# A two-layer graph network: setup with x in eight parts and first factors from spread scores, one block with the flag ahead of the last halves, and eight checks moved to ScalarE

### What is the reference?

```python
def _L0_gnn_ref(h, adj, W, a):
    Wh = h @ W
    s1 = Wh @ a[:F_out, 0]
    s2 = Wh @ a[F_out:, 0]
    e = jax.nn.leaky_relu(s1[:, None] + s2[None, :], negative_slope=0.2)
    e = jnp.where(adj > 0, e, NEG_BIG)
    return jax.nn.elu(jax.nn.softmax(e, axis=1) @ Wh)
def _L1_gnn_ref(input, adjacencyMatrix, W):
    d_inv_sqrt = jnp.sum(adjacencyMatrix, axis=1) ** (-0.5)
    A_norm = adjacencyMatrix * d_inv_sqrt[:, None] * d_inv_sqrt[None, :]
    return (A_norm @ input) @ W.T
x = _layernorm(x + _L0_gnn_ref(x, adj, L0_W, L0_a))
x = _layernorm(x + _L1_gnn_ref(x, adj, L1_W))
```

### What was edited?

x is loaded in eight parts instead of four, all from SyncE, while the identity and the weights are loaded from ScalarE's queue; eight matmuls on a constant run ahead of the first transpose. The attention vector is loaded as two rows and transposed on TensorE. The first row of factors comes from one product with a broadcast weight column, which gives the first scores already spread over all partitions, and an exponential over them, in place of four broadcast matmuls after the exponential. The first adjacency transposes stand ahead of the matmul that spreads the largest score, and the scaling of the features is cut into parts of 4, 4, 8, 8 and 8 tiles. In super 0 the tile 2 of each chunk, and in the last super the tiles 1 and 3 of its last two chunks, are checked by counting on ScalarE in layer 0, so that 60 late checks are left of 68. The flag is made ahead of the last two halves, and the general path stands in the same block, behind a load of the flag on each engine.

The core of the diff (the general path's own code is the same apart from what is shown; the blank lines and the order of the two functions are left out):

```diff
-SCALED = 8
-X_LOADS = 4
+SCALED = (0, 4, 8, 16, 24, 32)
+WARM = 8
...
+        def needed(eng):
+            eng.wait_ge(flag_set, 1)
+            return eng.value_load(flag[0:1, 0:1], min_val=0, max_val=1) != 0
+        def all_idle(eng):
+            eng.drain().then_inc(idle, 1)
+            eng.wait_ge(idle, 5)
+        def sync(sp):
+            flagged = needed(sp)
+            sp.wait_ge(last_st, 32)
+            with sp.If(flagged):
+                all_idle(sp)
...
         def dve_early(u, c):
-            first, last = isinstance(u, int) and u == 0, isinstance(u, int) and u == U - 1
-            if first:
-                return (0,)
-            return tuple(a for a in (0, 2) if a not in act_early(u, c))
+            if isinstance(u, int) and u == U - 1:
+                return (0, 2)
+            return (0,)
         def act_early(u, c):
-            return () if isinstance(u, int) and u in (0, U - 1) else (2,)
+            if isinstance(u, int) and u == U - 1:
+                return (1, 3) if c >= CH // 2 else ()
+            return (2,)
+        def zeros_at(u, c, a):
+            return a // 2 * 2 + c % 2 if u == U - 1 else c
...
-            return (30, 32, 34, 42, 50, 58, 64, 68)[w]
+            return (30, 33, 37, 44, 52, 60, 60, 60)[w]
...
+                sp.wait_ge(zeros_counted, zeros_until(u - 1, c + CH - SLOTS))
...
-            sp.dma_start(eye[:], ident).then_inc(eye_in, 16)
-            for q in range(X_LOADS):
-                supers = slice(q * U // X_LOADS, (q + 1) * U // X_LOADS)
-                sp.dma_start(x_sb[:, supers.start * TILES:supers.stop * TILES].rearrange("p (u a) f -> p u a f", a=TILES),
-                             x_v[supers].rearrange("u p a f -> p u a f")).then_inc(x_in[q], 16)
-                if q == 0:
-                    sp.dma_start(w0[:, 0:F], w_gat).then_inc(w0_in, 16)
-                    sp.dma_start(w1, w_gcn).then_inc(w0_in, 16)
-                    with nc.allow_non_contiguous_dma(reason="the attention vector is tiny"):
-                        sp.dma_start(a_sb, a_gat.rearrange("(k p) o -> p (k o)", p=P)).then_inc(w0_in, 16)
+            for g in range(U):
+                sp.dma_start(x_sb[:, g * TILES:(g + 1) * TILES, :], x_v[g]).then_inc(x_in[g], 16)
...
+            for last in range(w, U):
+                x1_again(last)
             for half in range(2):
                 sp.wait_ge(o_ready, U + half)
                 sp.dma_start(at(out_v, U - 1)[:, half_tiles[half].start:half_tiles[half].stop],
                              blk[:, 3, half_rows[half]].rearrange("p (a f) -> p a f", f=F)).then_inc(last_st, 16)
-            sp.wait_ge(last_st, 32)
+            general.sync(sp)
...
+            pe.wait_ge(warm_set, 1)
+            for n in range(WARM):
+                pe.matmul(tb[:, 1, 0:P], blk[:, 0, 0:P], blk[:, 0, 0:P], start=True, stop=True)
             pe.wait_ge(eye_in, 16)
             turn_x(0)
-            pe.wait_ge(w0_in, 48)
-            pe.transpose(tb[:, 0, 0:P], w0[:, 0:F], eye[:])
-            pe.transpose(tb[:, 0, P:2 * P], w1, eye[:]).then_inc(w0T_ready, 1)
+            pe.wait_ge(w0_in, 16)
+            pe.transpose(tb[:, 0, 0:P], w0[:, 0:F], eye[:]).then_inc(w0T_ready, 1)
+            pe.wait_ge(a_in, 16)
+            pe.transpose(tb[:, 1, 0:2], a_rows, eye[0:2, 0:2]).then_inc(a_ready, 1)
             turn_x(1)
-            pe.wait_ge(w0T_sb, 1)
-            pe.matmul(tb[:, 1, 0:2], w0T, a_sb, start=True, stop=True).then_inc(wa_ready, 1)
+            pe.wait_ge(w0T_sb, 2)
+            pe.matmul(tb[:, 1, P:P + 2], w0T, a_sb, start=True, stop=True).then_inc(wa_ready, 1)
+            turn_x(2)
             pe.wait_ge(wa_sb, 1)
             features(0)
-            for q in range(2, X_LOADS):
-                turn_x(q)
-                features(q - 1)
-            features(X_LOADS - 1)
+            for g in range(3, U):
+                turn_x(g)
+                features(g - 2)
+            features(U - 2)
+            pe.wait_ge(w1_in, 16)
+            pe.transpose(tb[:, 0, P:2 * P], w1, eye[:]).then_inc(w1T_ready, 1)
+            pe.wait_ge(xT_dve, U // 2)
+            pe.matmul(tb[:, 3, :], w0[:, F:F + 1].to_broadcast([P, P]), xT[:, 0:TILES, :].rearrange("p a n -> p (a n)"),
+                      start=True, stop=True).then_inc(s1_ready, 1)
+            features(U - 1)
             pe.wait_ge(smax_col, 2)
-            pe.transpose(tb[0:2, 0, 0:P], smax[:, 0:2], eye[:]).then_inc(smax_T, 1)
+            pe.transpose(tb[0:2, 1, 0:P], smax[:, 0:2], eye[:]).then_inc(smax_T, 1)
+            pe.wait_ge(w1T_sb, 1)
+            transposes(0, 0)
             pe.wait_ge(smax_one, 2)
-            pe.matmul(tb[:, 1, 0:2], ones, smax1[:, 2:4], start=True, stop=True).then_inc(smax_bc, 1)
-            pe.wait_ge(exps, 1)
-            for a in range(TILES):
-                last = pe.matmul(tb[:, 3, a * P:(a + 1) * P], r_col[:, a:a + 1].to_broadcast([P, P]), eye[:],
-                                 start=(a == 0), stop=True, skip_group_check=True)
-            last.then_inc(r0_ready, 1)
+            pe.matmul(tb[:, 1, P:P + 2], ones, smax1[:, 2:4], start=True, stop=True).then_inc(smax_bc, 1)
+            pe.wait_ge(smax_sb, 1)
+            for q in range(1, AHEAD):
+                transposes(0, q)
+            pe.wait_ge(exps, 3)
             pe.transpose(tb[0:JB, 2, 0:P], r_col, eye[:]).then_inc(rT_ready, 1)
-            for q in range(AHEAD):
-                transposes(0, q)
             pe.wait_ge(rT_sb, 1)
             pe.wait_ge(r0_sb, 1)
...
-            project(U - 1, (U - 1) % 2, half=0)
-            convolve(U - 1, late_turn, JB, half=1)
             pe.wait_ge(bad_ready, 2)
             pe.matmul(tb[0:1, 2, 0:1], badc[:, 0:1], ones_col[:], start=True, stop=False)
             pe.matmul(tb[0:1, 2, 0:1], badc[:, 1:2], ones_col[:], start=False, stop=True).then_inc(bad_sum, 1)
+            project(U - 1, (U - 1) % 2, half=0)
+            convolve(U - 1, late_turn, JB, half=1)
             project(U - 1, (U - 1) % 2, half=1)
+            general.tensor(pe)
...
+                    n = zeros_until(u, c) - len(act_early(u, c)) + act_early(u, c).index(a) + 1
                     if n > 1:
                         act.wait_ge(zeros_counted, n - 1)
+                    col = zeros_at(u, c, a)
...
+            act.dma_start(eye[:], ident).then_inc(eye_in, 16)
+            act.dma_start(w0[:, 0:F], w_gat).then_inc(w0_in, 16)
+            act.dma_start(a_rows, a_gat.rearrange("(k p) o -> k (p o)", p=P)).then_inc(a_in, 16)
+            act.dma_start(w1, w_gcn).then_inc(w1_in, 16)
             act.wait_ge(const_set, 5)
+            keep_xT(0)
+            keep_xT(2)
+            keep_features(0)
+            keep_features(1)
+            keep_xT(4)
+            keep_features(2)
+            keep_features(3)
+            keep_xT(6)
             row_sum(0)
-            keep_features(X_LOADS - 1)
+            keep_features(4)
+            keep_features(5)
             row_sum(1)
+            keep_features(6)
             row_sum(2)
+            keep_features(7)
             row_sum(3)
+            act.wait_ge(s_prep, 1)
+            act.activation(q_col[:], s_col[:, 1, :], ACT.Exp, scale=1.0 - SLOPE).then_inc(exps, 1)
+            act.activation(g_col, s_col[:, 1, :], ACT.Exp, scale=SLOPE).then_inc(exps, 1)
+            act.wait_ge(s1_prep, 1)
+            act.activation(r_row[:, 0, :], r_row[:, 0, :], ACT.Exp, scale=-(1.0 - SLOPE)).then_inc(r0_sb, 1)
             act.wait_ge(s_prep, 2)
             act.activation(r_col, s_col[:, 0, :], ACT.Exp, scale=-(1.0 - SLOPE)).then_inc(exps, 1)
-            act.activation(q_col[:], s_col[:, 1, :], ACT.Exp, scale=1.0 - SLOPE).then_inc(exps, 1)
-            act.activation(g_col, s_col[:, 1, :], ACT.Exp, scale=SLOPE).then_inc(exps, 1)
-            act.wait_ge(r0_ready, 1)
-            act.copy(r_row[:, 0, :], tb[:, 3, :]).then_inc(r0_sb, 1)
             act.wait_ge(rT_ready, 1)
...
+            count_zeros(0, 0)
             for n in range(TILES, LEAD * PPQ):
                 row_sum(n)
+            count_zeros(0, 1)
             act.wait_ge(r_stored, 16)
...
-            for part in range(1, JB // SCALED):
-                tiles = slice(part * SCALED, (part + 1) * SCALED)
-                pool.tensor_tensor(feat[:, tiles, 0:F + 1], feat[:, tiles, 0:F + 1],
-                                   g_col[:, tiles].rearrange("p (t o) -> p t o", o=1).to_broadcast([P, SCALED, F + 1]),
+            for lo, hi in zip(SCALED[1:], SCALED[2:]):
+                pool.tensor_tensor(feat[:, lo:hi, 0:F + 1], feat[:, lo:hi, 0:F + 1],
+                                   g_col[:, lo:hi].rearrange("p (t o) -> p t o", o=1).to_broadcast([P, hi - lo, F + 1]),
                                    ALU.mult).then_inc(feat_scaled_pool, 1)
...
+            dve.wait_ge(w0T_ready, 1)
+            dve.tensor_copy(w0T, tb[:, 0, 0:P]).then_inc(w0T_sb, 1)
+            dve.wait_ge(a_ready, 1)
```

(121 more changed lines are left out.)

651 lines of the change are left out of this document (321 added, 330 removed).

### Where does the old version spend its time?

One profiled execution on the slowest core, in us unless ns is written; L12 is line 12 of the kernel. 1 busy time (PEld: TensorE's weight loads), 2 busy tenths in 40 slices (PEclk: granted clock), 3 DMA queues, 4 the chain that ended last, 5 costly groups with the idle time before them and its releaser, 6 DMA issues.

```text
span 437.6 us, 8637 instructions
## 1 busy us (share of the span) xinstructions
PE 407.3 (93%) x3060; PEld 380.1 (87%) x3060; DVE 361.9 (83%) x724; ACT 368.2 (84%) x635; POOL 110.2 (25%) x115
## 2 busy tenths in 40 slices
PE   4959999999999999999999999997999999999960
PEld 3949999999999999999999999994677688888960
DVE  1378889999999999999999999836778677999982
ACT  2389688999999999999999796469999999999930
POOL 0051002023022022022022023032300057446660
PEclk9988999999999999999999999999999999999995
DMA  7859987879979979979879985049999957999930
GB/s 248 345 195 347 359 286 218 298 240 356 322 254 353 312 249 357 307 241 360 308 232 349 312 266 217 1 117 396 399 402 365 397 175 206 348 318 367 371 129 28
DMA packets 36488, 124.19 MB, mean 284 GB/s; under 512 B 4353, under 2 KB 5025, under 8 KB 36193
## 3 DMA queue, kind: packets, MB, share of 16 engines
q1 hardware_dynamic: 33904, 115.03, 74.9%
q0 software_dynamic: 2496, 8.65, 5.1%
q10 hardware_dynamic: 48, 0.02, 0.0%
HBM read 115.28 MB, written 8.40 MB: 283 GB/s over the span
## 4 chain that ended last, share of the span: by engine, by line
PE 59%; DVE 15%; ACT 13%; issue 5%; POOL 4%; DMA 2%; SPq 0%; DVEq 0%; POOLq 0%; ACTq 0%
PE acc L505 48%; ACT wide L728 11%; DVE marks L856 8%; PE tb L437 6%; PE acc L450 2%; DVE blk L948 2%; DVE h L1076 2%; POOL blk L828 2%; DVE stats L1004 2%; PE acc L543 1%; POOL rstd L775 1%; DMA feat<-in_adj 1%; DMA adjT<-in_x 1%; PE tb L427 1%; DVE mv L1013 1%
## 5 line engine op out<-in xcount | busy, mean ns | idle before, releaser
L505 PE MATMUL acc<-feat,blk 128*128 128x129 f32 x2048 | 241.8, 276 | 2.8 <-DVE blk L948 2.8
L505 PEld LDWEIGHTS acc<-feat,blk 128*128 128x128 f32 x2048 | 235.7, 193 | 3.9 <-DVE blk L948 3.2
L948 DVE SCALAR_TENSOR_TENSOR blk<-r_row,q_col,tb 128x512 f32<-128x512 f32 x256 | 181.9, 741 | 19.7 <-PE acc L505 11.3
L543 PE MATMUL acc<-wide,y_sb 128*128 128x512 f32 (+1 forms) x576 | 122.2, 371 | 4.1 <-ACT wide L728 4.1
L728 ACT CAST wide<-adjT 128x1024 fp32r<-128x1024 uint8 x128 | 122.6, 1047 | 0.4 <-PE acc L543 0.4
L543 PEld LDWEIGHTS acc<-wide,y_sb 128*128 128x128 f32 x576 | 95.6, 189 | 28.2 <-ACT wide L728 12.4
L611 ACT ACTIVATE adj<-chunk 128x1024 uint8<-128x1024 f32 x104 | 108.6, 1046 | 0.4 <-ACT adjT L651 0.4
L658 ACT COPY adjT<-tb 128x512 int32<-128x512 int32 x64 | 36.3, 577 | 33.7 <-DVE blk L948 33.5
L856 DVE SCALAR_TENSOR_TENSOR marks<-feat 128x1024 uint8<-128x1024 f32 x42 | 52.1, 1242 | 7.0 <-DMA feat<-in_adj 3.1
L856 DVE SCALAR_TENSOR_TENSOR marks<-chunk 128x1024 uint8<-128x1024 f32 x36 | 50.8, 1411 | 0.0
L437 PE MATMUL tb<-eye,adj 128*128 128x128 f32 x256 | 38.9, 277 | 0.0
(11 more groups left out here) (89 smaller groups left out, 214.6 us busy)
## 6 DMA issues: line engine op xcount, KB each, us to landing
chunk<-in_adj SPq DMA_DIRECT2D x128, 512.0 KB, 5.3
feat<-in_adj SPq DMA_DIRECT2D x42, 512.0 KB, 5.7
adj<-in_adj SPq DMA_DIRECT2D x26, 512.0 KB, 5.6
y_scratch<-yp POOLq DMA_DIRECT2D x8, 512.0 KB, 7.6
adjT<-in_x SPq DMA_DIRECT2D x4, 512.0 KB, 5.6
x<-in_x SPq DMA_DIRECT2D x8, 256.0 KB, 6.4
x_scratch<-x POOLq DMA_DIRECT2D x8, 256.0 KB, 2.9
y_sb<-y_scratch SPq DMA_DIRECT2D x1, 2048.0 KB, 8.7
```

The costliest lines, as they stand in the source:

```text
L505: last = pe.matmul(sums[:, a // 2, a % 2, :], blk[:, k % RING, a * P:(a + 1) * P], feat[:, k, 0:F + 1], start=(k == 0 and a % 2 == 0), sto ...
L543: last = pe.matmul(acc[:, bank, rows], y_sb[:, t, part, :], wide_at(n, half)[:, t % group, :], start=(t == 0 and part == 0), stop=(t == JB ...
L948: dve.scalar_tensor_tensor(blk[:, k % RING, :], r_row[:, par, :], q_col[:, k:k + 1], tb_byte[:, k // QUAD % BANKS, :, k % QUAD], ALU.max, ...
```

### How fast was the old version?

| | value |
|---|---|
| time, median of 3 runs | 438.44 us (437.83 to 440.37) |
| time of the profiled execution | 439.47 us |
| its span | 437.6 us |
| TensorE matmul busy | 407.3 us (93%) |
| VectorE busy | 361.9 us (83%) |
| ScalarE busy | 368.2 us (84%) |
| GpSimd busy | 110.2 us (25%) |
| granted TensorE clock, mean | 0.979 |

### Did it help?

Change in run time: -2.9%.

The changed kernel took 426.34 us, median of 4 runs (425.14 to 427.26), beside 439.05 us for the kernel before (437.83 to 440.37): a ratio of 0.971, with a 95% interval of 0.966 to 0.975. The profiled execution took 427.26 us.

The account below looks back on a forecast made before the run. TensorE was taken to pace layer 0 and, with ScalarE's widening casts, layer 1, so gains come at the two ends: 2 + 1.5 + 2.5 + 2 = 8 us, giving 430.4 us, range 426.0 to 434.5.

Parts of the forecast that it names:

- A gain ahead of the first matmul carries to the end: Whole kernel: TensorE paces layer 0 and, with ScalarE's widening casts, layer 1, so a setup gain should reach the end.
- strongest way to slower: Checks added to ScalarE delay first-super second-chunk transposes and last-super y loads, some 4 us each; 442 us, slower chance 0.03.
- Its other half: Last super: the checks added to ScalarE hold back the y loads, some 4 us.
- Earlier start and fed passes, 2 us: Setup: with eighths of x TensorE starts near 5 us, stays fed and ends near 20.8 instead of 22.8; 2 us gained.
- From the features to the first weights, 1.5 us: Setup's end: broadcast matmuls go, half the adjacency transposes move ahead, against a PSUM pass and an exponential; 1.5 us gained.
- The last late checks, 2.5 us: Kernel's end: eight late checks leave VectorE, none beside GpSimd's last scaling (3.80 against 1.91 us), earlier residual; 2.5 us gained.
- After the last factors, 2 us: Span's end: 6.9 us follow the flag (last store's landing, second block's start, flag load, branch); 2 us of that gone.

### Why was the prediction right in kind and too small?

The change was forecast to gain 8 us, to 430.4 us with a range of 426.0 to 434.5 us, and gained 12.7 us (439.05 to 426.34); in the profiled executions, 12.3 us of span. Each part gained in the place forecast, but that the median still lies in the range is partly luck: it stands 0.3 us above the low end, and two of the four timings (425.14 and 425.43 us) lie below it. The main cause is the setup: the first weights start at 22.98 instead of 28.82 us, 5.84 us earlier, and since TensorE sets the pace from there on, the lead is still 5.86 us at the first product of layer 1. The rest is the last rows of layer 1, 3.6 us, and the end of the kernel, 2.9 us in the profile.

**A gain ahead of the first matmul carries to the end: right.** With 5.84 us at the first weights and 5.86 us at layer 1, nothing was lost in layer 0 between these two profiles (262.2 us each). Still, the checks moved to ScalarE did cost there: with the four added counts of the first super cut to 16 columns, layer 0 took 261.1 us. The prediction's strongest way to slower, that these counts hold up the transposes of the second chunk, was thus a true mechanism, at about 1 us instead of 4. Its other half, that the added checks of the last super hold back the loads for layer 1, left no mark in these times. (Two holds of 4 us each would have given 446 us, not the 442 us that the prediction put there.) That the cost does not show between the two profiles is likely because the kernel before lost time at the same place in another way: TensorE waited 2.03 us for weights that stood behind a check on VectorE (its timeline, 22 to 34 us):

```profile
33.10 1.22 PE L505 MATMUL acc<-feat,blk 128*128 128x129 f32 x6 [2.03 <-DVE blk L948]
```

In two other profiles with the layer 0 of the kernel before it took 261.4 and 261.5 us, so up to 0.8 us may have been lost after all.

**Earlier start and fed passes, 2 us: too small by 2.4 us.** This is the term that missed most: the features were ready at 19.06 instead of 23.46 us, 4.4 us earlier. The step took it that TensorE waits until 8.2 us for the second quarter of x and then has 22.8 less 8.2 us of work of its own, "some 15 us". The wait was small, and the work was not fixed. In the kernel before TensorE already started at 4.92 us and stood idle for only 0.84 us ahead of the second quarter, and the same feature passes show two durations (its timeline, 0 to 22 us; start us, busy us, engine, line, instruction):

```profile
4.92 1.94 PE L427 MATMUL tb<-eye,adjT 128*128 128x128 f32 x8 [4.92 <-DMA adjT<-in_x]
...
8.24 1.97 PE L427 MATMUL tb<-eye,adjT 128*128 128x128 f32 x8 [0.84 <-DMA adjT<-in_x]
...
11.06 3.84 PE L450 MATMUL acc<-adjT 128*128 128x130 f32 x16 [0.63 <-DVE adjT L889]
...
16.40 2.02 PE L450 MATMUL acc<-adjT 128*128 128x130 f32 x16
```

Sixteen passes took 3.84 us from 11.06 us on and 2.02 us from 16.40 us on: TensorE ran at the slow rate until about 16 us. In the changed kernel the slow passes are the constant matmuls, between 1.06 and 4.85 us, while x is still on its way, and the transposes and features after them run at the fast rate. (It does not last: in the stretches from 22 to 28 us, around the first weights, the granted clock is 0.50 again.) With only these eight matmuls left out, the features were ready at 21.2 us, near what the prediction had said for the whole change (20.8), and the first weights came at 25.12 instead of 22.98 us. The change's warm-up was in the diff and had no term in the sum; it is worth 2.1 us. The remainder of this term, 28.82 - 25.12 less the 1.44 us of the next, is 2.3 us, near the 2 us forecast for the feeding; it is a difference, and no run put in the eighths or the second queue alone.

The two parts may hang together. With the constant matmuls alone added to the kernel before, TensorE of the profiled execution waited 2.38 us for x right after its first transposes, the granted clock was 0.50 from 8.8 to 15.2 us, and the first weights did not move (29.11 us). But the six of its ten executions with a mean granted clock of 0.977 or more took 432.85 to 435.62 us, beside a median of 439.25 us before, so the matmuls alone seem to pay in most of them. With x in four parts in the changed kernel, TensorE waited 0.20 us at the end of the constant matmuls, its passes stayed slow until past 8 us, and the first weights came 1.70 us later. The Trainium skill, in "TensorE: Matmul & The Clock Gate", Part 1, says that TensorE's clock is 1.2 GHz by default and 2.4 GHz once it has been kept busy, and falls back when idle. The traces agree on the two levels: passes of 0.24 and about 0.12 us, and in the one profile whose clock column shows the slow stretch, a granted clock of 0.50.

**From the features to the first weights, 1.5 us: right.** From the first reduction of the scores to the first weights it was 28.82 - 23.46 = 5.36 us before and 22.98 - 19.06 = 3.92 us after, 1.44 us less. In two other profiles in which these steps are as before it was 5.92 us, which makes the gain 2.0 us: the four broadcast matmuls that the change removes took 2.08 us there instead of 1.51.

**The last late checks, 2.5 us: right mechanism, size 3.6.** In the kernel before, with eight checks fewer and the other 60 spread as in the changed kernel, the stretch from the first layer-1 product to the last factors took 135.1 us; it was 139.1 us before and 135.5 us in the changed kernel. That kernel took 435.07 us, 0.8% less than before. The prediction counted the scaling on GpSimd (3.80 against 1.91 us) and a little for an earlier residual. It left out a second turn of the same kind: the scaling one round earlier took 4.75 us beside checks and 1.76 us without, and GpSimd's root ahead of each scaling took 1.97 us beside checks and 1.03 us without. The Trainium skill, in "SBUF — State Buffer", Who interferes with whom, says that a VectorE instruction with two SBUF inputs contends with a GpSimd instruction that reads SBUF. The check reads its piece as both inputs, and the two pairs of durations agree.

**After the last factors, 2 us: right place, size 2.9 to 4.8.** With the general path put back into a second block and the flag left early, the span ended 7.5 us after the start of the last factors, as before; with one block, 4.66 us in the changed kernel and about 2.75 us in three kernels that differ from it elsewhere. So it is the second block that costs (3.9 us by the medians, 430.20 and 426.34 us), and with two blocks the early flag gives nothing back; one block with the flag made last was not run. The estimate had no row for the block's start; it was sized by guess.

What stays open: what decides when TensorE reaches and keeps the fast rate. In the two other profiles with the changed kernel's setup its passes turned fast only after 6 us, though no wait stood ahead of them. Open too is what the 1.09 us wait for ScalarE's table load in the new setup is worth.

### What carries over to other kernels?

Before taking a stretch of matmuls as work that must be paid, compare the same form early and late in the trace: passes of 0.24 and 0.12 us of one form mean a slow rate, and a few constant matmuls under the first loads can pay (2.1 us here). Whether the gain survives a wait for the real work differed from execution to execution. A check that is off the critical path can still slow what runs beside it; look for the same GpSimd form at two durations (4.75 and 1.76 us). And a rare path behind a flag is better put into the same block: the second block cost 2.9 to 4.8 us though it did nothing. The flag was made early in every one-block kernel here; whether it has to be was not tested. Look at what a reordering leaves in the way, too: here a table load of 1.28 us slid from the idle start onto the path.

### What did the hardware show that was not expected?

The clock column reads 1.00 for the kernel before from 0 to 26 us, although its passes took 0.24 us until 16 us; with the warm-up added it reads 0.50 from 8.8 to 15.2 us for passes of the same 0.24 us. The stretch of the kernel before with the slow passes (us from start to end and length; busy us of PE, PEld, DVE, ACT, POOL; the granted clock; DMA share; GB/s):

```profile
4.90:16.10 11.20, 9.71 (x43) 8.99 (x44) 2.70 (x7) 2.24 (x5) 0.00 (x0) 1.00 0.98 367
```

The column seems to know a change only once one has been recorded, so the first microseconds are read from pass durations.

The last store of 128 KB can end late by a sixteenth: 9 of its 144 packets came up to 1.8 us after the others, beside an instruction load, and the span ended 4.66 instead of about 2.75 us after the last factors. In the four profiles of one-block kernels, nine packets trail in each of the five stores at the end that such a load runs beside and in none of the other three. That the load caused it was not tested.
